# Weighing eight chunks in a row in the key loop of a perceiver layer

## The edit

There are eight probability buffers instead of four; two of them lie over `wk_s` and `wv_s`, which are free by then. The key loop goes in batches of 8, 4 and 2 chunks: per batch, a piece of maxima and two scores are repeated for all its chunks, and then all chunks up to two behind the last scored one are weighed in a row. Turned maxima go to bank 4, one of the two score banks, in place of a bank of the accumulators, inside the run of weighings; `turn_max` waits for exponentials instead of for the copy of the accumulators, `keep_max` comes two chunks later, and the copy of the first accumulator two pieces later.

```diff
-PT = 4
+PT = 8
+BATCHES = (8,) * 6 + (4,) * 2 + (2,) * 4
+LAG = 2
...
-        probs = at("probs", [P, PT, BANK], 128)
+        probs = [at(f"probs{i}", [P, BANK], kib) for i, kib in enumerate((128, 130, 132, 134, 150, 158))]
...
         def max_bank(p):
-            return 7 if p <= PAIRS // 2 else 6
+            return 7 if p == 0 else 4
...
-                if g % 8 == 5 and g // 8 + 1 < PAIRS:
+                if g % 8 == 7 and g // 8 + 1 < PAIRS:
                     keep_max(g // 8 + 1)
...
             def turn_max(p):
                 pe.wait_ge(rowmax, 2 * p + 2)
-                if p >= 5:
-                    pe.wait_ge(acc_kept, 1)
+                if p >= 1:
+                    pe.wait_ge(expd, KB // 2 * p - 1)
...
-            for g in range(0, CHUNKS + 2, 2):
+            g, a, done = 0, 6, 0
+            for size in BATCHES:
...
-                a = 6 + g // 2
-                if a < NPIECE:
-                    max_piece(a)
-                if g < CHUNKS:
+                for _ in range(size // 2):
+                    if a < NPIECE:
+                        max_piece(a)
+                        a += 1
                     score(g)
                     score(g + 1)
-                if g >= 2:
-                    weigh(g - 2)
-                    weigh(g - 1)
-                if g % 8 == 4 and g // 8 + 1 < PAIRS:
-                    turn_max(g // 8 + 1)
+                    g += 2
+                while done < g - LAG:
+                    if g % 8 == 0 and g < CHUNKS and done == g - LAG - 2:
+                        turn_max(g // 8)
+                    weigh(done)
+                    done += 1
+            while done < CHUNKS:
+                weigh(done)
+                done += 1
...
-                if a == 23:
+                if a == 25:
                     dve.wait_ge(weighed, CHUNKS // 2)
```

More of the change, by code:

```diff
@@ L136, in perceiver_layer @@
         wk_s, wk_hi, wk_lo = sb("wk_s", [P, KC, C]), sb("wk_hi", [P, KC, C], F32R), sb("wk_lo", [P, KC, C], F32R)
+        probs.append(wk_s[:].rearrange("p k c -> p (k c)"))
         wv_s, wv_hi, wv_lo = sb("wv_s", [P, KC, C]), sb("wv_hi", [P, KC, C], F32R), sb("wv_lo", [P, KC, C], F32R)
+        probs.append(wv_s[:].rearrange("p k c -> p (k c)"))
         wo_s, wo2_s = sb("wo_s", [P, KC, C]), sb("wo2_s", [P, KC, C])
@@ L349, in _ @@
                     act.wait_ge(weighed, g - PT + 1)
-                nc.scalar.activation(probs[:, g % PT, :], ps[:, 4 + g % 2, :], ACT.Exp).then_inc(expd, 1)
-                if g % 8 == 5 and g // 8 + 1 < PAIRS:
+                nc.scalar.activation(probs[g % PT][:], ps[:, 4 + g % 2, :], ACT.Exp).then_inc(expd, 1)
+                if g % 8 == 7 and g // 8 + 1 < PAIRS:
                     keep_max(g // 8 + 1)
@@ L633, in weigh @@
                         last = nc.tensor.matmul(ps[row:row + VW, *acc_place(p)],
-                                                vals[:, kb, 2 * p + j, :], probs[:, g % PT, (2 * n + j) * T:(2 * n + j + 1) * T],
+                                                vals[:, kb, 2 * p + j, :], probs[g % PT][:, (2 * n + j) * T:(2 * n + j + 1) * T],
                                                 start=(c == 0), stop=(c == KB // 2 - 1), skip_group_check=True)
```

## The computation

```python
attn = jnp.einsum('blhd,bmhd->bhlm', q, k) * scale
attn = jnp.where(memory_mask[:, None, None, :], attn, -jnp.inf)
attn = jax.nn.softmax(attn, axis=-1)
attn = jnp.nan_to_num(attn, nan=0.0)
out = jnp.einsum('bhlm,bmhd->blhd', attn, v).reshape(B, L, C)
```

## The kernel as it stood

| | |
|---|---|
| median of 3 runs | 189.25 us |
| the profiled execution's own time | 189.24 us |
| its span in the trace | 187.4 us |
| TensorE matmul busy | 176.7 us (94%) |
| VectorE, ScalarE, GpSimd busy | 120.8, 86.8, 104.1 us |
| maxima reductions, 32 | 39.0 us, mean 1222 ns |
| exponentials, 64 | 34.7 us, mean 595 ns |
| granted TensorE clock, share of full speed | 0.998 |

### One profiled run, no edit

One profiled execution on the slowest core, in us unless ns is written; L12 is line 12 of the kernel. 1 busy time (PEld: TensorE's weight loads), 2 busy tenths in 40 slices (PEclk: granted clock), 3 DMA queues, 4 the chain that ended last, 5 costly groups with the idle time before them and its releaser, 6 DMA issues.

```text
span 187.4 us, 3532 instructions
## 1 busy us (share of the span) xinstructions
PE 176.7 (94%) x1442; PEld 141.3 (75%) x1442; DVE 120.8 (64%) x187; ACT 86.8 (46%) x156; POOL 104.1 (56%) x65
## 2 busy tenths in 40 slices
PE   7677999999999999999999999999899989999994
PEld 7444689986777777777788883479699868888893
DVE  2477848778677768868922569999633774444442
ACT  3266245436666756666856071032045364444420
POOL 8047994009800799999990499800005609985520
PEclk9999999999999999999999999999999999999999
DMA  5890498918998996006008500000065087100000
GB/s 158 253 324 9 100 206 178 196 28 170 208 217 235 361 411 255 7 3 224 0 3 247 206 2 0 0 0 3 0 231 217 10 336 261 69 0 3 0 0 28
DMA packets 6436, 24.18 MB, mean 129 GB/s; under 512 B 1298, under 2 KB 1810, under 8 KB 4628
## 3 DMA queue, kind: packets, MB, share of 16 engines
q1 hardware_dynamic: 6420, 23.96, 42.9%
HBM read 17.53 MB, written 0.13 MB: 94 GB/s over the span
## 4 chain that ended last, share of the span: by engine, by line
PE 72%; DVE 14%; DMA 4%; POOL 3%; ACT 2%; SPq 2%; issue 2%; POOLq 0%; DVEq 0%
PE ps L525 19%; PE ps L596 11%; PE ps L633 9%; PE ps L619 9%; PE ps L788 6%; PE ps L577 4%; DMA cs<-in_cst 4%; PE ps L725 4%; DVE prod L951 3%; DVE prod L999 2%; PE ps L772 2%; PE ps L605 2%; POOL kstack_a L447 1%; POOL rstd L442 1%; PE ps L669 1%
## 5 line engine op out<-in xcount | busy, mean ns | idle before, releaser
L885 DVE TENSOR_REDUCE part_max<-ps 128x1 f32<-128x1024 f32 x32 | 39.0, 1222 | 13.9 <-PE ps L596 13.9
L350 ACT ACTIVATE probs<-ps 128x512 f32<-128x512 f32 x64 | 34.7, 595 | 17.9 <-PE ps L619 17.6
L486 POOL TENSOR_TENSOR gate_up_lo<-gate_up,gate_up_hi 128x1024 fp32r<-128x1024 f32 x16 | 37.7, 2378 | 1.4 <-DVE h L1025 0.5
L491 POOL TENSOR_TENSOR down_lo<-down,down_hi 128x1024 fp32r<-128x1024 f32 x8 | 19.5, 2440 | 11.9 <-ACT down_hi L365 11.9
L577 PE MATMUL ps<-cs 128*128 128x128 f32 x180 | 22.0, 276 | 0.0
L577 PEld LDWEIGHTS ps<-cs 128*128 128x128 f32 x180 | 21.2, 192 | 0.7 <-issue 0.7
L633 PE MATMUL ps<-probs,vals 128*32 128x128 f32 x512 | 20.7, 279 | 0.1
L441 POOL TENSOR_SCALAR rstd<-mv 128x1 f32<-128x1 f32 x3 | 0.9, 296 | 28.3 <-DVE mv L836 28.3
L1047 DVE SCALAR_TENSOR_TENSOR th<-th,ps 128x512 f32<-128x512 f32 x8 | 5.5, 687 | 15.8 <-ACT th L406 15.8
L633 PEld LDWEIGHTS ps<-probs,vals 128*32 128x32 f32 x512 | 12.0, 109 | 4.6 <-ACT probs L350 0.3
L447 POOL TENSOR_SCALAR kstack_b<-mask_u,cs 2x2048 fp32r<-2x2048 uint8 x4 | 8.2, 2056 | 12.1 <-PE ps L525 11.8
(11 more groups left out here) (176 smaller groups left out, 357.1 us busy)
## 6 DMA issues: line engine op xcount, KB each, us to landing
gate_up<-in_wgu SPq DMA_DIRECT2D x8, 1024.0 KB, 6.5
down<-in_wdn SPq DMA_DIRECT2D x8, 512.0 KB, 4.5
ctx_raw<-in_ctxT SPq DMA_DIRECT2D x4, 512.0 KB, 8.0
kstack_a<-k_hi SPq DMA_DIRECT2D x8, 256.0 KB, 4.3
kstack_b<-k_hi SPq DMA_DIRECT2D x8, 256.0 KB, 5.2
kstack_a<-k_lo SPq DMA_DIRECT2D x4, 256.0 KB, 4.7
kstack_b<-k_lo SPq DMA_DIRECT2D x4, 256.0 KB, 5.1
wqkv_s<-in_wqkv SPq DMA_DIRECT2D x1, 768.0 KB, 6.7
```

Source lines behind the costliest of these rows:

```text
L350: nc.scalar.activation(probs[:, g % PT, :], ps[:, 4 + g % 2, :], ACT.Exp).then_inc(expd, 1)
L486: nc.gpsimd.tensor_tensor(gu_lo[e][:, kc, :], gu_w[e][:, kc, :], gu_hi[e][:, kc, :].bitcast(F32), ALU.subtract).then_inc(gu_lo_done, 1)
L491: nc.gpsimd.tensor_tensor(dn_lo[e][:], dn_w[e][:], dn_hi[e][:].bitcast(F32), ALU.subtract).then_inc(dn_lo_done, 1)
L885: nc.vector.tensor_reduce(part_max[:, a:a + 1], ps[:, 2 * (a % 2):2 * (a % 2) + 2, :], AX.XY, ALU.max).then_inc(piece_max, 1)
```

## On the chip

Run time stayed within half a per cent, up by 0.31%.

The kernel after takes 189.75 us (median of 20 runs) against 189.14 us before (20 runs): a ratio of 1.0031, 95% interval 1.0019 to 1.0043. It is a little slower, where a little faster was forecast. Times are medians of all runs; ratios and their intervals leave out the few runs in a slower state (one of each kernel here, two of the twelve with the end of the loop put back).

What follows compares the result with a forecast made beforehand. TensorE was taken to bound the key loop. Savings of 0.45 and 0.2 us against losses of 0.3 and perhaps 0.1 left 0.2 to 0.3 per eight chunks, some 1.5 in all, less about 0.5: 188.3 us, range 186.2 to 190.5.

Steps and rivals of the forecast that it cites:

- the gap on leaving the weighing: Key loop, from weighing to next maxima: about 0.15 to 0.19 us per step; paid once in four steps, saving 0.45 us.
- Turning a maximum inside the weighing: Key loop: turning a maximum, 0.41 us of loads, now splits the weighing and may add 0.1 us.
- The run of scores goes faster than ScalarE: Four steps of maxima and scores: scores wait for exponentials, needing about 4.8 us instead of 4.5, so 0.3 goes back.
- The sum: Key loop: gains less losses leave 0.2 to 0.3 us per eight chunks, six times, some 1.5 us.
- maxima right behind scores: Key loop: maxima directly following scores save about 3 x 0.06 = 0.2 us per eight chunks.
- About 0.5 us lost at the end: Tail of the key loop: the last turned maximum waits for exponentials, costing about 0.5 us.
- The strongest way to slower: Score runs stall on ScalarE, which idles while eight chunks are weighed; 0.3 us net loss per eight chunks gives 191.0 us.

## Looking back

### Why the prediction was wrong

**The main cause.** The kernel after is 0.6 us slower (189.75 against 189.14 us) because weighing many chunks in a row pulls the scores together into runs too, and in a run every score waits for an exponential. There are two score banks, so a score waits for the exponential two chunks back. In the old order the weighing between two steps of maxima and scores hid that; in a run nothing does. Per eight chunks the weighing with its turned maximum fell from 2.74 to 2.33 us, and the run of maxima and scores rose from 4.52 to 4.95 us: 7.28 us where it was 7.26, so the batches of eight gain nothing, and the batches of four behind them lose. With half of every exponential left out the run fell to 4.31 us and the whole kernel to 184.2 us, while the same cut in the old order left its eight chunks at 7.26 us and gave 187.78 us. That shows the gain to be there in TensorE's order, and the wait for the exponentials to have taken it back. It is not ScalarE's rate that binds: ScalarE is busy 3.26 of 3.48 us in the run, and at its own pace of 0.49 us an exponential two of them take 0.98 us, where a step of two chunks in the run takes 1.19 to 1.20. The step is the way round one bank: 0.60 us for the exponential, 0.05 to the loads of the next score, 0.54 from there to the next exponential.

**Where the 0.6 us are.** Nearly all in one batch of four chunks near the end, without maxima: ScalarE idles while the four chunks before are weighed (0.84 us before its next exponential), and TensorE then waits 0.66 us for it. The batch's scores take 2.11 us, where the same four chunks in batches of two took 1.54. The batch of four before it loses 0.19 us, and the two chunks behind it give 0.21 back, as their scores then wait for no exponential. With the end of the loop put back to batches of two, and its last turned maximum to the old place, the kernel took 189.36 us, a ratio of 1.0002 (0.9986 to 1.0017) to the kernel before. With that turned maximum moved alone it still took 189.61 us, a ratio of 1.0021 (1.0007 to 1.0035), and the scores of the batch still 2.11 us.

**Point by point.**

- *TensorE bounds the loop; the gap on leaving the weighing is paid at every step.* Right: 0.41 us came back per eight chunks from the weighing, for 0.45 less 0.1 forecast.
- *Turning a maximum inside the weighing may add 0.1 us.* It did not. From its first load to the next maxima it is 1.06 us (76.80 to 77.86), of which two weighed chunks are about 0.42 (six took 75.53 to 76.80, 1.27) and the leaving gap 0.20; some 0.44 us remain, as before (7.26 less four steps of 1.70, 0.46).
- *The run of scores goes faster than ScalarE and needs 4.8 us instead of 4.5.* That a score waits for the exponential two chunks back was right; it was 4.95 instead of 4.52, a loss of 0.43 where 0.3 was forecast. The forecast went by ScalarE's rate, 1.09 / 2 = 0.545 us an exponential, and doesn't say how 4.8 follows from it. The reading was off: 1.09 us is from the start of one exponential to the end of the next: each takes 0.60 and they start 0.49 apart. The run goes by the way round a bank, 1.19 us for two chunks, which is slower than either figure.
- *The sum: "That leaves 0.2 to 0.3 us per eight chunks, six times."* This step failed, by its addition. The 0.2 us for maxima right behind scores were counted as a gain, beside a loss of 0.3 taken on the full length of the run. But the 4.8 us of the run, held against 4.5, already contained all that a quicker start of the maxima could bring: where one engine waits for another, a shorter piece of its work is a longer wait. Without the double count the sum was 0.45 - 0.3 - 0.1 = 0.05 us per eight chunks, 0.3 in all, and with the 0.5 us lost at the end a forecast of slightly slower. Measured per eight chunks: -0.02. The double count makes up 1.2 of the 1.6 us between the change forecast (-1.0) and the change measured (+0.6).
- *About 0.5 us lost at the end, where the last turned maximum waits for exponentials.* The size was right (0.58 us from chunk 48 on), the reason mostly not: with the copy of that turned maximum out of the way the loop got only 0.12 us shorter. That the size came out is luck.
- *The strongest way to slower, 191.0 us.* It was what happened, at a smaller size: in the batches of eight the wait for ScalarE gave back the gain and no more, and only in the batches of four did it cost more than they gained.

The Trainium skill, "Perfetto Trace Analysis", section "Optimizing Scalar/DVE Operations", says that ScalarE and VectorE, where not saturated, may still cause bubbles on other engines, and that breaking up their instructions may then let work finish sooner. The trace agrees on the first half, with ScalarE 46% busy over the span and TensorE waiting for it in every run. Breaking up the exponentials wasn't tried here.

### What to carry to other kernels

Grouping one kind of work saves the changes between kinds, but it pulls the other kinds together too, and each then meets the wait for the engine behind it. Before batching, work out the way round one buffer, from the trace: the other engine's time for one piece, and the time from its end until it can start on the next piece in that buffer. Here that was 0.60 + 0.05 + 0.54 = 1.19 us for two chunks, against a step of maxima and scores of 0.92 us that TensorE could do. The other engine's rate alone (0.98 us for two exponentials) says too little; what a third score bank would bring was not tried. And when one sum has both "this part gets shorter" and "this part now waits", take the longer of the two times for the part, once.

### What the runs showed of the hardware that was not expected

- With nothing to wait for, a step of maxima and scores takes 0.92 us in the run (70.58 to 71.50), where 1.07 was thought (1.13 less 0.06). Loads of maxima start 0.58 us after those of the scores ahead of them (70.92 to 71.50); loads of the weighing start 0.79 us after (85.71 to 86.50 in the kernel before).
- An exponential of 128x512 takes 0.60 us, and two in a row start 0.49 us apart (76.09 and 76.58), so the end of one overlaps the next by some 0.1 us. The 1.09 us of a row of two is therefore not twice the pace.
- Weighing two chunks in a row costs about 0.42 us (1.27 us for six), and 0.57 us alone with the way out.
